# First attention: both score products from fp32r high and low parts (48 rows), paired in 64-row halves of the TensorE array

### Which function is being tuned?

```python
x = L0_attn_x                                   # [4, 2048, 256] float32
# first attention: 16 heads of 16 columns, full softmax over 2048 keys
h = _layernorm(x)
Q, K, V = (split_heads(h @ W.T + b) for W, b in ((Wq, bq), (Wk, bk), (Wv, bv)))
scores = einsum('bhqd,bhkd->bhqk', Q, K) / 4 + prior_lambda * _gaussian_mask(L)
attn = softmax(scores, axis=-1)
x = x + (merge_heads(attn @ V) @ Wo.T + bo)
# then: layer norm, and two layers (DEPTH = 2) of windowed attention
# (8 heads of 64, windows of 128) and a gated GELU feed-forward
x = x + _L0_ffn_ref(_layernorm(x), ...)
return x
```

### Which lines change?

Q and K are each split into two float32r parts, high and low, in place of three bf16 parts; three products of parts (high x high, low x high, high x low) stand in 48 rows, with the maxima and ones 51. The operands of a head lie twice in the array's rows: keys 0 to 1023 in partitions 0 to 50, keys 1024 to 2047 in partitions 64 to 114. First-pass products come in the order of key quarters 0, 2, 1, 3, so that two neighbours lie in different halves. A chunk of the second pass has 512 columns of each half, written to the two banks of a double bank. Exp reads both with one instruction of 128 x 2 x 512. Products with V are issued for a key block of each half together, eight matmuls at a time, and both first-pass products of a step now come behind them. A projection is evicted by one ScalarE and one VectorE instruction, where it had two of ScalarE and three of VectorE, or of GpSimd and ScalarE. A head's operands are fetched by 8 DMAs (6 before), its maxima rows by 6 (3 before). The main loop keeps its 288 steps.

```diff
-CHUNK = 1024
-CHUNKS = NK * TQ // CHUNK
+NH = NK // 2
+CHUNK = 512
+CHUNKS = NH * TQ // CHUNK
-BANKS = [(qb, c) for qb in range(BLOCKS) for c in range(L // 512)]
+BANKS = [(qb, c) for qb in range(BLOCKS) for c in (0, 2, 1, 3)]
-RING = 4 * TQ
+RING = 2 * TQ
...
-        n = min(TQ - q, 512 - s % 512)
-        yield s % CHUNK // 512, s % 512, kb, q, n
+        n = min(TQ - q, end - s)
+        for half in range(2):
+            yield half, s % CHUNK, kb + NH * half, q, n
...
-    qp = [sb(f"qp{i}", [128, TQ], BF16) for i in range(3)]
-    kp = [sb(f"kp{i}", [128, L], BF16) for i in range(3)]
+    qp = [sb(f"qp{i}", [128, TQ], F32R) for i in range(3)]
+    kp = [sb(f"kp{i}", [128, NH * 128], F32R) for i in range(3)]
...
         def scores(g, qb, c):
...
-            eng.matmul(bk, qp[s][0:96, qb * 128:qb * 128 + 128], kp[s][0:96, c * 512:c * 512 + 512], start=True, stop=True).then_inc(full, 1)
+            r, o = 64 * (c // 2), c % 2 * 512
+            eng.matmul(bk, qp[s][r:r + ROWS, qb * 128:qb * 128 + 128], kp[s][r:r + ROWS, o:o + 512], start=True, stop=True).then_inc(full, 1)
...
         def chunk(n):
...
-                m = eng.matmul(w[:, o:o + w_], kp[s][0:99, kb * 128:kb * 128 + 128], qp[s][0:99, q:q + w_],
+                o, r, kc = bk * 512 + col, 64 * bk, kb % NH * 128
+                m = eng.matmul(w[:, o:o + w_], kp[s][r:r + MAXED, kc:kc + 128], qp[s][r:r + MAXED, q:q + w_],
...
         def values_product(b):
...
-            for j in range(4):
-                o = b * TQ % RING + j * NP4
-                m = eng.matmul(po[32 * j:32 * j + 32, 0:NP4], v[:, kb, g, :], pr[:, o:o + NP4],
-                               start=kb == 0, stop=kb == NK - 1, skip_group_check=True)
+            for half in range(2):
+                for j in range(4):
+                    o = b * TQ % RING + j * NP4
+                    m = eng.matmul(po[32 * j:32 * j + 32, 0:NP4], v[:, a0 + NH * half, g, :], pr[:, half, o:o + NP4],
+                                   start=a0 == half == 0, stop=a0 == NH - 1 and half == 1, skip_group_check=True)
...
-            banks_now = list(first_pass(n))
-            for what in banks_now[:1]:
-                scores(*what)
-            while done < HA * NK and done < blocks_done(max(n, 0)):
+            while done < HA * NH and done < blocks_done(max(n, 0)):
                 values_product(done)
                 done += 1
-            for what in banks_now[1:]:
+            for what in first_pass(n):
                 scores(*what)
...
 (ScalarE, exp of a chunk)
-            t = eng.activation(pr[:, o:o + w], wide[n % 2][:, 0:w], ACT.Exp, scale=0.25)
+            both = wide[n % 2][:, :].rearrange("p (h n) -> p h n", h=2)
+            t = eng.activation(pr[:, :, o:o + w], both[:, :, 0:w], ACT.Exp, scale=0.25)
...
 (VectorE, the low part of a projection; the three-step splits are gone)
+        def project(what):
+            m, (i, k), w = PROJECTS.index(what), turns[what], width(what[1], what[3])
+            high, low = (stage[m % len(stage)][:, t, 0:w] for t in range(2))
+            dve.wait_ge(s_high, m + 1)
+            eng.scalar_tensor_tensor(low, banks[i][:, 0:w], bias[what[1]][:, what[2]:what[2] + 1], high.bitcast(F32), ALU.add, ALU.subtract).then_inc(s_free[i], 1)
...
 (GpSimd)
+        for n, r in enumerate((32, 96)):
+            for i in range(3):
+                t = eng.memset(kp[i][r:r + 32, :].bitcast(F32), 1.0)
...
 (SyncE, a head's operands)
+            for half in range(2):
+                r, keys = 64 * half, slice(half * NH * 128, (half + 1) * NH * 128)
+                for dst, src in ((qp[s][r:r + 32, :], q[:, :, :].rearrange("t r l -> r t l")), (qp[s][r + 32:r + 48, :], q[0, :, :]),
+                                 (kp[s][r:r + 32, :], k[0, :, keys].unsqueeze(1).to_broadcast([16, 2, NH * 128])), (kp[s][r + 32:r + 48, :], k[1, :, keys])):
+                    eng.dma_start(dst.bitcast(F32), src).then_inc(s_pack[s], 16)
```

More of the change, by code:

```diff
@@ L36 @@
 NX = BLOCKS + 1
-QPART = [0, 1, 2, 0, 1, 0]
-KPART = [0, 0, 0, 1, 1, 2]
+ROWS = 3 * DA
+MAXED = ROWS + 3
 class Queue:
@@ L203 @@
 NS9 = TQ // 128
-RING = 4 * TQ
-assert len(BANKS) == PER_STEP * CHUNKS and CHUNKS * CHUNK == NK * TQ
+RING = 2 * TQ
+assert len(BANKS) == PER_STEP * CHUNKS and CHUNKS * CHUNK == NH * TQ
 def chunk_pieces(k):
@@ L331, in attention @@
     sb, xs, xk, ident = ph.sb, S0.xs, S0.xk, S0.ident
-    parts = {n: nc.dram_tensor(n + "_parts", [2, 3, 128, w], BF16, kind="Internal").ap() for n, w in (("q", TQ), ("k", L))}
-    stage = [S0.raw[:, i * 768:i * 768 + 768].bitcast(BF16).rearrange("p (t n) -> p t n", t=3) for i in range(4)]
+    parts = {n: nc.dram_tensor(n + "_parts", [2, 2, 128, w], F32, kind="Internal").ap() for n, w in (("q", TQ), ("k", L))}
     hn_all = sb("hn", [128, 2, 4, D])
@@ L336, in attention @@
     hT = sb("hT", [128, 2, L])
-    qp = [sb(f"qp{i}", [128, TQ], BF16) for i in range(3)]
-    kp = [sb(f"kp{i}", [128, L], BF16) for i in range(3)]
+    qp = [sb(f"qp{i}", [128, TQ], F32R) for i in range(3)]
+    kp = [sb(f"kp{i}", [128, NH * 128], F32R) for i in range(3)]
     v = sb("v", [128, NK, HA, 2 * DA])
-    pr = sb("pr", [128, RING])
+    pr = sb("pr", [128, 2, RING])
     wt = {n: sb("w" + n, [128, 2, D]) for n in "qkvo"}
@@ L345, in attention @@
     tmp_all = sb("tmp", [128, 4, 512])
-    tmp = [tmp_all[:, i, :] for i in range(4)]
-    less, less_k = sb("less", [128, 512]), sb("less_k", [128, 512])
+    stage = [S0.raw[:, i * 1024:i * 1024 + 1024].bitcast(F32R).rearrange("p (t n) -> p t n", t=2) for i in range(3)]
+    stage += [tmp_all[:, 2 * i:2 * i + 2, :].bitcast(F32R) for i in range(2)]
     junk = sb("junk", [128, 512], BF16)
@@ L367, in attention @@
     nm, r1 = sb("nm", [128, BLOCKS]), sb("r1", [128, BLOCKS])
-    pk, row = sb("pk", [128, 3, BLOCKS], BF16), sb("row", [3 * BLOCKS, 128], BF16)
+    pk, row = sb("pk", [128, 3, BLOCKS], BF16), sb("row", [3 * BLOCKS, 128], F32R)
     NF = HA * EXTRA
@@ L378, in attention @@
     bank = [ph.ps(f"b{i}", [128, 512]) for i in range(3)]
-    wide = [ph.ps(f"w{i}", [128, CHUNK]) for i in range(2)]
+    wide = [ph.ps(f"w{i}", [128, 2 * CHUNK]) for i in range(2)]
     po = ph.ps("po", [128, 512])
@@ L384, in attention @@
     packs = {CHUNKS * (g - 2) + 1: g for g in range(2, HA)}
-    by_vector = [("project", "k", 0, j) for j in range(4)]
-    by_pool = [p for p in PROJECTS if p not in by_vector]
     s_ident, s_x, s_wqk, s_wv, s_wo, s_const = S0.s_ident, ph.sems("x", 4), ph.sem("w_qk"), ph.sem("w_v"), ph.sem("w_o"), ph.sem("const")
@@ L391, in attention @@
     s_dve, s_ve, s_rstd, s_norm = ph.sem("dve_step"), ph.sem("var"), ph.sem("rstd"), ph.sem("normed")
-    s_whole, s_part, s_pack, s_row = ph.sem("proj_whole"), ph.sems("parts_stored", 4), ph.sems("pack", 3), ph.sems("row", 3)
-    s_klo, s_kstep, s_lo, s_lostep, s_second = ph.sem("k_split"), ph.sem("k_split_step"), ph.sem("split"), ph.sem("split_step"), ph.sem("second_part")
+    s_high, s_part, s_pack, s_row = ph.sem("proj_high"), ph.sems("parts_stored", len(stage)), ph.sems("pack", 3), ph.sems("row", 3)
     s_nh, s_vones, s_kones = ph.sem("nh"), ph.sem("v_ones"), ph.sem("k_ones")
@@ L402, in attention @@
     FRONT_IN = 16 * 4
-    PACK = 16 * 6
+    PACK = 16 * 8
+    ROW = 16 * 6
     AT = 16 * 5
     def split_done(what):
-        return (s_klo, by_vector.index(what) + 1) if what in by_vector else (s_lo, by_pool.index(what) + 1)
+        return s_free[turns[what][0]], turns[what][1]
     def stored(what):
         m = PROJECTS.index(what)
-        return s_part[m % 4], 16 * (m // 4 + 1)
+        return s_part[m % len(stage)], 16 * (m // len(stage) + 1)
     def tensor(eng):
@@ L480, in chunk @@
             s, w = g % 3, wide[n % 2]
-            pe.wait_ge(s_row[s], 48 * (g // 3 + 1))
-            pe.wait_ge(s_kones, 1)
+            pe.wait_ge(s_row[s], ROW * (g // 3 + 1))
+            pe.wait_ge(s_kones, 2)
             pe.wait_ge(s_setup, 3)
@@ L491, in chunk @@
             for bk, col, kb, q, w_ in chunk_pieces(k):
-                o = bk * 512 + col
-                m = eng.matmul(w[:, o:o + w_], kp[s][0:99, kb * 128:kb * 128 + 128], qp[s][0:99, q:q + w_],
+                o, r, kc = bk * 512 + col, 64 * bk, kb % NH * 128
+                m = eng.matmul(w[:, o:o + w_], kp[s][r:r + MAXED, kc:kc + 128], qp[s][r:r + MAXED, q:q + w_],
                                start=bk not in begun, stop=True, skip_group_check=True)
@@ L501, in values_product @@
         def values_product(b):
-            g, kb = divmod(b, NK)
-            i, k = turns["values", kb // 2]
-            pe.wait_ge(s_free[i], k)
+            g, a0 = divmod(b, NH)
+            for kb in (a0, a0 + NH):
+                i, k = turns["values", kb // 2]
+                pe.wait_ge(s_free[i], k)
             pe.wait_ge(s_vones, 1)
             pe.wait_ge(s_exp, blocks_begun_at(b))
-            if kb == 0 and g:
+            if a0 == 0 and g:
                 pe.wait_ge(s_osb, g)
-            for j in range(4):
```

(58 more changed lines are left out.)

### What does the profiler show before the change?

One profiled execution on the slowest core, in us unless ns is written; L12 is line 12 of the kernel. 1 busy time (PEld: TensorE's weight loads), 2 busy tenths in 40 slices (PEclk: granted clock), 3 DMA queues, 4 the chain that ended last, 5 costly groups with the idle time before them and its releaser, 6 DMA issues. The chain is left out here.

```text
span 1087.5 us, 20254 instructions; the slowest of 8 cores (1084.6 to 1087.5 us)
## 1 busy us (share of the span) xinstructions
PE 980.9 (90%) x7618; PEld 559.7 (51%) x7618; DVE 825.4 (76%) x1877; ACT 613.3 (56%) x1061; POOL 315.0 (29%) x295
## 2 busy tenths in 40 slices
PE   4799999999999999999999887889688988897888
PEld 2442232343333333333333575777678866776787
DVE  6884676868877888778772368999877489998884
ACT  3443554746665666666657344777663346776642
POOL 2650030000000000000000146888522058884330
PEclk9995799999999999999999988999899999998999
DMA  7420021101111300111100036454520144535100
GB/s 215 133 80 24 2 48 29 30 4 30 30 30 29 88 24 10 28 29 30 30 7 7 14 86 148 101 131 96 137 66 8 38 102 114 137 92 132 37 15 30
DMA packets 54368, 65.89 MB, mean 61 GB/s; under 512 B 15331, under 2 KB 36030, under 8 KB 54206
## 3 DMA queue, kind: packets, MB, share of 16 engines
q1 hardware_dynamic: 54270, 64.59, 22.9%
HBM read 29.70 MB, written 6.17 MB: 33 GB/s over the span
## 5 line engine op out<-in xcount | busy, mean ns | idle before, releaser
L665 ACT ACTIVATE a_pr<-a_w 128x1024 f32<-128x1024 f32 (+1 forms) x288 | 281.1, 977 | 207.7 <-PE a_w L498 160.0
L785 DVE TENSOR_REDUCE a_mx<-a_b 128x1 f32<-128x512 f32 x335 | 228.2, 690 | 66.0 <-PE a_b L475 64.0
L475 PE MATMUL a_b<-a_kp,a_qp 96*128 96x512 bf16 x550 | 212.9, 399 | 7.7 <-DVE a_bo L924 3.2
L512 PE MATMUL a_po<-a_pr,a_v 128*32 128x288 f32 x2048 | 182.3, 428 | 1.4 <-ACT a_pr L665 1.2
L493 PE MATMUL a_w<-a_qp,a_kp 99*128 99x512 bf16 (+3 forms) x768 | 179.2, 336 | 2.9 <-DMA a_qp<-a_row 2.9
L792 DVE CUSTOM_DVE_ANT_0 a_junk<-a_b,a_gw 128x512 bf16<-128x512 f32 x184 | 127.2, 691 | 40.4 <-PE a_b L475 36.4
L966 POOL CAST a_pk<-a_nm 128x9 bf16<-128x9 f32 x16 | 3.1, 194 | 439.1 <-DVE a_nm L798 421.3
L475 PEld LDWEIGHTS a_b<-a_kp,a_qp 96*128 96x128 bf16 x550 | 50.5, 96 | 142.2 <-issue 115.1
L493 PEld LDWEIGHTS a_w<-a_qp,a_kp 99*128 99x128 bf16 x768 | 71.5, 100 | 66.2 <-issue 17.6
L1722 POOL TENSOR_TENSOR l_p<-l_p,l_rc 128x512 f32<-128x512 f32 (+1 forms) x72 | 99.0, 1400 | 19.5 <-DVE l_rc L1611 19.5
L1475 ACT ACTIVATE l_p<-l_p,l_nm 128x256 f32<-128x256 f32 (+1 forms) x144 | 71.1, 495 | 44.7 <-DVE l_nm L1604 44.5
(11 more groups left out here) (257 smaller groups left out, 1627.6 us busy)
## 6 DMA issues: line engine op xcount, KB each, us to landing
l_keys<-l_queries SPq DMA_DIRECT2D x114, 128.0 KB, 2.4
l_queries<-l_queries SPq DMA_DIRECT2D x76, 128.0 KB, 2.4
k_parts<-raw SPq DMA_DIRECT2D x8, 384.0 KB, 2.6
a_kp<-k_parts SPq DMA_DIRECT2D x16, 192.0 KB, 3.4
raw<-in_wqkv SPq DMA_DIRECT2D x6, 512.0 KB, 4.7
raw<-in_w SPq DMA_DIRECT2D x2, 1408.0 KB, 8.5
l_tab<-in_rotary SPq DMA_DIRECT2D x19, 128.0 KB, 2.4
xk<-in_x SPq DMA_DIRECT2D x4, 512.0 KB, 5.5
```

The costliest lines, as they stand in the source:

```text
L475: eng.matmul(bk, qp[s][0:96, qb * 128:qb * 128 + 128], kp[s][0:96, c * 512:c * 512 + 512], start=True, stop=True).then_inc(full, 1)
L512: m = eng.matmul(po[32 * j:32 * j + 32, 0:NP4], v[:, kb, g, :], pr[:, o:o + NP4], start=kb == 0, stop=kb == NK - 1, skip_group_check=True)
L665: t = eng.activation(pr[:, o:o + w], wide[n % 2][:, 0:w], ACT.Exp, scale=0.25)
L785: t = eng.tensor_reduce(mx[g % 2][:, qb, c:c + 1], banks[i], X, ALU.max)
```

### What were the times without the change?

| | |
|---|---|
| median of 3 runs | 1100.72 us (1099.27 to 1101.13) |
| profiled execution, slowest core | span 1087.5 us |
| PE / PEld busy | 980.9 us (90%) / 559.7 us (51%) |
| DVE / ACT / POOL busy | 825.4 (76%) / 613.3 (56%) / 315.0 us (29%) |
| ACT exp, L665 | 288 of 977 ns mean |
| DVE maxima, L785 and L792 | 335 of 690 ns and 184 of 691 ns mean |
| PE first pass, L475 | 550 records, 212.9 us |
| PE values, L512 | 2048 records, 182.3 us |
| PE second pass, L493 | 768 records, 179.2 us |

### What happened to the run time?

Run time went up by 4.0%.

| | before | after |
|---|---|---|
| median | 1099.99 us (1090.01 to 1101.13, 4 runs) | 1141.98 us (1138.5 to 1148.06, 4 runs) |
| ratio | | 1.0395 (95%: 1.0333 to 1.0458) |
| mean granted clock of the cores, profiled run | 0.937 to 0.964 | 0.865 to 0.897 |
| mean span of the eight cores, profiled run | 1086.2 us | 1132.0 us |

The account below looks back on a forecast made before the run. TensorE set the pace, with VectorE's 1.42 us a step as the next floor. Savings of 55 us in the loop, some 6 at low clock and perhaps 2 in the prologue, less about 3, gave about 60: 1041 us, range 1008 to 1082.

Parts of the forecast that it names:

- all 244 steps: Main loop from 150 us to its end: about 244 steps, each 0.225 us shorter, 55 us saved in all.
- strongest counter-case: Halves don't run together, or idling TensorE gets half clock: a step 0.1 us dearer over 288 steps, 1130 us; slower 0.11.
- transfers: Doubled row fetches and bigger transfers: take about 3 us back from the gain.
- TensorE's work falls to 1.34 us at best: Main loop: products paired in two halves cost 0.43 us a step in place of 0.85, leaving TensorE about 1.34 us.
- VectorE's 1.42 us is the floor: Main loop: VectorE works 0.806 of a 1.765 us step, 1.42 us, and so limits the step once TensorE's work falls.
- a step takes 1.54: Main loop: 1.54 us a step, as weight loads may not hide and VectorE sometimes waits; 1.765 before.
- 0.225 shorter: Main loop: the saving in us taken for each of about 244 steps, 55 us together.
- The stages behind the loop: After the main loop: no change expected.
- the 2 us of shorter splits: Prologue: shorter splits of the operands save perhaps 2 us.
- the 430 us: Main loop from 150 us to its end: about 430 us, divided by 1.765 us a step to count 244 steps.

### Why was the prediction wrong?

**The main cause.** The products did get cheaper, but TensorE no longer filled the step and started to wait, and a waiting TensorE was granted 1.2 GHz in place of 2.4 for much longer than it had waited. In the first attention's main loop the time at half clock went from 36 to 206 us (mean of the cores), and the time in which TensorE has no work from 2 to 46 us. At full clock a step of the loop fell from 1.76 to 1.63 us, which over 288 steps is 507 - 469 = 38 us won. The loop took 519.7 us before and 562.8 after, so half clock, with the waits ahead of it, costs 562.8 - 469 = 94 us, where it had cost 13: 81 us lost. The difference, 43 us, is nearly the 46 us by which the mean span of the cores grew and the 42 us between the medians (1099.99 to 1141.98 us); the slowest cores of the two profiled executions lie 59 us apart, as the one was the fastest of its four and the other the slowest.

**"The time falls by 60 us, to 1041 us, with 1008 to 1082 us as its range": wrong.** It rose by 42 us. The step that failed is the clock. The prediction read a granted clock of 1.00 from 300 to 400 us and priced all 244 steps at it; that clock had been read under a TensorE busy for 99.98 of 100 us, and the change was to take just that away. Its own strongest counter-case named this ("a TensorE that idles more is granted half its clock for long stretches") and put it at 1130 us, 12 below what came, but the chance of being slower was given as 0.11. That 1130 is near is luck in part: it took 29 us for the whole, where there were 81 us of loss against 38 of gain.

**Where the waits come from.** The longest is one that the prediction filed under transfers, with all of them "about 3 us": the maxima rows of a head now go to both halves of the array, in six fetches issued over 4.70 us where three took 2.38, and they are due after four steps, which are themselves shorter. TensorE waited 1.4 to 1.5 us for them in most heads, in all 19 us a core. Of the 206 us at half clock, 117 lie in stretches that began within 8 us of such a wait. With the first pass two steps further ahead, a change of one constant, the kernel took 1098.59 us (ratio to the kernel before 1.0076, interval 1.0043 to 1.0109, where it had been 1.0395), and its loop 518.7 us in place of 562.8: that one wait is worth 35 us by the ratios and 44 by the loops, most of the loss. Its length accounts for 19 us; the rest is clock.

**"TensorE's work falls to 1.34 us at best, VectorE's 1.42 us is the floor, a step takes 1.54": the mechanism held, the sizes in part.** Pairs run side by side: a pair of second-pass products of 512 columns each gave way to the next after 0.24 us, or 0.33 where the prior's products follow, and a first-pass pair, behind the products with V, after 0.34 us; in the kernel before, two products of 512 columns one behind the other took 0.43 to 0.44 us. In the steps that are like those counted, 60 to 250 of the loop, a step at full clock fell from 1.765 to 1.58 us, 0.04 more than forecast, which over 244 steps is some 9 us. But the last 23 steps, which have no first pass, got longer, from 1.27 to 1.54 us, where the prediction counted them as 0.225 shorter: another 11 us. No engine fills a step: in 60 to 250 at full clock TensorE is busy for 1.40 us of it and VectorE for 1.28, less than the 1.42 that was read from the kernel before. The products with V of two key blocks, 1.18 us at a stretch, go ahead of both score products, and VectorE was seen waiting 0.91 us for the product behind them. That this order is the reason wasn't tried.

The Trainium skill, TensorEngine Tiling (Array Packing), Performance Considerations, warns that tiling speeds up TensorE and not the emptying of PSUM, which may then be the bottleneck. The trace agrees in part: TensorE stood 9.3 and 7.1 us on the slowest core until VectorE had emptied a bank (two kinds of maxima), but VectorE was itself idle for a fifth of the steps at full clock.

**A low clock without a change of the products.** The kernel before, with its first pass two steps less ahead, waited 2.2 us once a head, and took 1354.73 us (ratio 1.2405): 531 us of its loop were at half clock, 38 to 41 us behind most waits, with bf16 products one at a time and a TensorE busy through nearly all of the stretches. So neither float32r nor the half-array is needed.

The Trainium skill, TensorE: Matmul & The Clock Gate, Part 1, says that the throttled state is the default and that activity releases it. The runs agree with that direction: with more work per step, thrown away, the kernel with the longer lead became faster. A paired product of 256 columns a step took it from 1098.59 to 1080.5 us (ratio to the kernel before 0.9892, interval 0.9866 to 0.9919), half-clock time from 137 to 48 us. One of 512 columns brought half-clock time to about 20 us, but cost 0.07 us a step more, and the kernel took 1090.78 us (0.9967, 0.9923 to 1.001).

**Waits aren't the whole cause.** With the longer lead and the first pass unpaired, TensorE waited no more than with pairs (28 against 31 us), but half-clock time rose from 137 to 205 us and the kernel took 1144.92 us. And the kernel before with its score products cut to 48 of 96 and 99 rows, as busy and with 1.7 us of waits, took 1157.53 us (ratio 1.0566), with 160 us at half clock: there the full clock came back after 112.6 us where it had after 34.1 to 41.0, and on three of the cores it went behind a wait of 0.39 us, for 81.9 us, where the kernel before lost nothing behind the same wait. So products that fill less of the array make a full clock easier to lose and slower to come back. That this works in the changed kernel itself was not shown: a pair of its products fills 2 x 48 or 2 x 51 rows, and its loop opens with only 10.2 to 17.1 us at half clock.

**What stays open.** How the 115 to 178 us at half clock with the longer lead divide between short waits for banks and thinly filled products was not separated; 91 us of their mean of 137 lie in stretches whose longest wait in the 8 us before was 0.2 to 0.5 us. With the added pair of 256 columns, five drops on three cores had no wait over 0.14 us in the 8 us before them. In the kernel with 48 rows, values of exp were all 1 and the maxima those of other sums; that neither matters wasn't shown. Why the clock was 0.81 at times on two cores with the added pair isn't known.

**What held.** The stages behind the loop did not change: 481.7 us before, 481.4 after (means of the cores). The start did not get the 2 us of shorter splits: the loop began at 82 to 85 us before and at 85 to 88 us after. It ended at 605.6 us on the slowest core before, so the 430 us that the prediction took for the loop from 150 us on are some 456; with them it would have forecast 3 us more.

### What carries over to other kernels?

A granted clock of 1.00 that was read under a TensorE that never waited need not outlast a change that makes it wait: before pricing a cut in its work at full clock, compare the work left with the next engine's (here 1.40 us a step against 1.28) and look for waits that the cut uncovers, small transfers above all. Where TensorE ceases to be the bottleneck, start what it waits for earlier (here two steps, worth 35 to 44 us), and consider some thrown-away work of its own, in a small dose (256 columns a step won 18 us, 512 columns 12). A wait's price is not its length: 2.2 us once a head cost a fully busy kernel 24%.

### What did the runs show of the hardware that had not been expected?

- After a wait of about 2.2 us the clock stayed at 0.50 for 38 to 41 us although TensorE was busy for nearly all of them; in the changed kernel, after waits of 1.3 to 1.6 us, the first stretch was 3.4 us in 51 of 67 cases and 13.7 in 12.
- How many rows of the array a product fills matters for the clock at equal busy time: with 48 rows in place of 96 and 99 the stretch at 0.50 that opens the loop lasted 112.6 us on every core, in place of 34.1 to 41.0 us. Behind waits of 0.39 and 0.46 us the thin products lost the clock on three and on five cores; the full ones kept it on all eight. On the slowest core the thin products also kept a full clock for over 350 us.
- Float32r products in 64-row halves run side by side: the two of a pair start 3 to 4 ns apart, and two of 512 columns gave way to the next after 0.24 us, after 0.33 us where the prior's products followed, and after 0.34 where the pair stood behind the products with V.
- With all eight cores in the loop and the added pair of 256 columns, two cores of one die ran 61 and 48 us of it at a granted clock of 0.81.
